# Other operand and other load to wait for in TensorE's filler matmuls, in a fused cross-attention and mixture-of-experts block

## The edit

The filler's moving operand moves from columns 0 to 255 of R (the constants and the first 95 columns of the identity) to the 256 columns that start where the constants end: the identity and the triangle. The wait for the constants' load ahead of the fillers becomes a wait for the triangle's. Each semaphore value is waited for once per engine; later requests for the same value cost no instruction. The stationary operand, shape, counts and destinations are the same.

```diff
         cst = alloc(161)
-        warm = R[:, 0:256]
+        warm = R[:, alloc.top:alloc.top + 256]
         ident, tri, ones = alloc(128), alloc(128), alloc(128)
...
             def keep_warm(count, key):
                 if count:
                     on.wait_ge(s.ld_id, 16)
-                    on.wait_ge(s.ld_cst, 16)
+                    on.wait_ge(s.ld_tri, 16)
                     on.wait_ge(*q_free(*key))
                 for k in range(count):
                     pe.matmul(q_bank(*key)[:, 0:256], ident, warm, start=True, stop=True)
```

## The program it belongs to

```python
def attention_part(x, ctx):                      # x is layer-normed already
    Q = (x @ Wq).reshape(B, T, 4, 32); K = (ctx @ Wk).reshape(B, G, 4, 32)
    scores = einsum('bthd,bghd->bhtg', Q, K) / sqrt(32)
    topv, topi = top_k(scores, 32)
    attn = scatter(softmax(topv), topi).mean(axis=heads)
    c_t = attn @ (ctx @ Wv) * text_mask
    h = layernorm(x) ; h = h * (1 + g * scale_in(c_t)) + g * shift_in(c_t)
    y = s4d(h)                                   # y = irfft(rfft(h) * Kf) + h * D_skip
    y = y * (1 + g * scale_out(c_t)) + g * shift_out(c_t)
    xt = x + y
    xt = xt + gelu(layernorm(xt) @ W1 + b1) @ W2 + b2
    return layernorm(xt)

def expert_part(x):                              # x is layer-normed already
    logits = x @ gate_w ; e = argmax(logits) ; xs = x * sigmoid(max(logits))
    return (silu(xs @ rt_gate[e]) * (xs @ rt_up[e])) @ rt_down[e] + shared_swiglu(x)

x = x + tanh(g_xattn[0]) * attention_part(norm(x), ctx)
x = x + tanh(g_ffn[0]) * expert_part(norm(x))
```

## Where the time went without the edit

| what | value |
|---|---|
| device time, median of 3 (range) | 1734.77 us (1733.64 to 1739.17) |
| the profiled execution: its time, its span | 1733.64 us, 1731.5 us |
| mean granted TensorE clock, share of full speed | 0.953 |
| busy: TensorE, VectorE, ScalarE, GpSimd | 1539.1, 1346.4, 1147.9, 1196.9 us |
| chain that ended last: PE, DVE, POOL, ACT, issue, DMA | 32%, 27%, 17%, 15%, 7%, 2% |
| granted clock at 0-10, 10-20, 20-30, 30-43 us | 1.00, 0.92, 0.50, 0.89 |
| granted clock at 43-86, 86-216, 216-400, 400-1600 us | 0.85, 0.92, 0.91, 0.97 |
| filler matmuls (L1770): count, busy us, median ns | 1118, 291.1, 379 |

### Its profile

One profiled execution on the slowest core, in us unless ns is written; L12 is line 12 of the kernel. 1 busy time (PEld: TensorE's weight loads), 2 busy tenths in 40 slices (PEclk: granted clock), 3 DMA queues, 4 the chain that ended last, 5 costly groups with the idle time before them and its releaser, 6 DMA issues.

```text
span 1731.5 us, 22439 instructions
## 1 busy us (share of the span) xinstructions
PE 1539.1 (89%) x7358; PEld 1139.6 (66%) x7369; DVE 1346.4 (78%) x2168; ACT 1147.9 (66%) x2101; POOL 1196.9 (69%) x1341
## 2 busy tenths in 40 slices
PE   5887868898988898899998999899989998999997
PEld 3555655565656665667686767676767776767796
DVE  7798899988989898878888888888888995112221
ACT  2588955786587659665887588758876687134442
POOL 1498766767867786788678876897689858633422
PEclk8899989989998999789999999999999999999999
DMA  7200121002101300223322232233132211842431
GB/s 217 68 4 4 52 73 31 13 25 63 36 12 33 72 19 15 59 64 80 95 73 71 67 95 55 71 83 98 49 77 64 86 32 39 265 145 94 90 50 22
DMA packets 97223, 115.27 MB, mean 67 GB/s; under 512 B 17840, under 2 KB 74168, under 8 KB 96964
## 3 DMA queue, kind: packets, MB, share of 16 engines
q1 hardware_dynamic: 85348, 100.32, 19.9%
q0 software_dynamic: 11760, 13.52, 5.1%
HBM read 75.48 MB, written 19.58 MB: 55 GB/s over the span
## 4 chain that ended last, share of the span: by engine, by line
PE 32%; DVE 27%; POOL 17%; ACT 15%; issue 7%; DMA 2%; SPq 0%; POOLq 0%; DVEq 0%; ACTq 0%
DVE R L1460 9%; DVE ZB L1464 6%; POOL ZB L773 4%; PE PS L2191 4%; DVE ZB L1456 3%; PE PS L2039 3%; PE PS L1770 3%; PE PS L2068 3%; ACT ZB L1049 3%; DVE R L1452 2%; ACT R L1055 2%; POOL ZB L775 2%; ACT R L1052 2%; PE PS L1820 2%; PE PS L2027 2%
## 5 line engine op out<-in xcount | busy, mean ns | idle before, releaser
L1460 DVE MAX8 R<-ZB 128x8 f32<-128x1024 f32 x384 | 471.0, 1227 | 10.9
L1464 DVE MATCH_REPLACE8 ZB<-R,ZB 128x1024 f32<-128x1024 f32 x256 | 309.4, 1209 | 0.0
L1770 PE MATMUL PS<-R 128*128 128x256 f32 x1118 | 291.1, 396 | 17.3 <-ACT R L1052 14.4
L773 POOL TENSOR_TENSOR ZB<-ZB 128x1024 f32<-128x1024 f32 x96 | 231.7, 2413 | 72.0 <-ACT ZB L1049 71.8
L1052 ACT ACTIVATE R<-PS 128x512 f32<-128x512 f32 (+6 forms) x404 | 173.7, 467 | 147.3 <-PE PS L2039 47.5
L1770 PEld LDWEIGHTS PS<-R 128*128 128x128 f32 x1118 | 212.1, 198 | 62.9 <-ACT R L1052 23.6
L775 POOL TENSOR_TENSOR ZB<-ZB 128x1024 f32<-128x1024 f32 x96 | 226.7, 2361 | 7.5
L1452 DVE MAX8 R<-PS 128x8 f32<-128x1024 f32 x128 | 155.8, 1217 | 8.2 <-PE PS L1793 8.2
L1456 DVE MATCH_REPLACE8 ZB<-R,PS 128x1024 f32<-128x1024 f32 x128 | 155.5, 1214 | 0.0
L1049 ACT ACTIVATE ZB<-ZB,R 128x1024 f32<-128x1024 f32 x128 | 147.1, 1149 | 4.2
L1049 ACT ACTIVATE R<-R 128x32 f32<-128x32 f32 (+2 forms) x356 | 96.6, 272 | 71.5 <-DVE R L1460 39.1
(11 more groups left out here) (256 smaller groups left out, 3150.3 us busy)
## 6 DMA issues: line engine op xcount, KB each, us to landing
ZR<-ZR SPq DMA_DIRECT2D x96, 128.0 KB
ZB<-in_L_ffn_rt_gate SPq DMA_DIRECT2D x21, 512.0 KB, 4.1
ZB<-in_L_ffn_rt_up SPq DMA_DIRECT2D x21, 512.0 KB, 5.0
ZB<-in_L_ffn_rt_down SPq DMA_DIRECT2D x21, 512.0 KB, 5.8
R<-in_x SPq DMA_DIRECT2D x16, 512.0 KB, 3.9
ZB<-in_ctx SPq DMA_DIRECT2D x8, 768.0 KB, 4.9
R<-xs_d SPq DMA_DIRECT2D x39, 128.5 KB, 2.1
out<-R SPq DMA_DIRECT2D x32, 128.0 KB, 3.5
```

The lines of the kernel that those rows point to most:

```text
L773: pool.tensor_tensor(e, e, w, ALU.mult).then_inc(s.g_att, 1)
L1460: vec.max(ml[:, 8 * r:8 * r + 8], w).then_inc(s_tk[n % 2], 1)
L1464: vec.match_replace(w, ml[:, 8 * r:8 * r + 8], w, NEG).then_inc(s_tk[n % 2], 1)
L1770: pe.matmul(q_bank(*key)[:, 0:256], ident, warm, start=True, stop=True)
```

## Forecast, written ahead of the run

The prediction took the chain through TensorE's two head fillers to set the end, with nothing behind taking up the shift. It summed 1734.8 + 8.6 (stall) + 0.3 (clock) = 1743.7 us, range 1738.5 to 1748.5.

## On the chip

New time over old: 1.0052, so slower.

| | before | after |
|---|---|---|
| device time, median of 20 (range) | 1733.3 us (1728.56 to 1743.03) | 1742.58 us (1735.62 to 1748.78) |
| the profiled execution: time, span | 1733.64 us, 1731.5 us | 1737.76 us, 1735.6 us |
| mean granted TensorE clock of it | 0.953 | 0.959 |
| busy TensorE, VectorE, ScalarE, GpSimd | 1539.1, 1346.4, 1147.9, 1196.9 us | 1535.6, 1350.4, 1146.9, 1195.9 us |

The ratio of the times is 1.0052, 95% interval [1.0037, 1.0066]: on 1733.3 us that is 6.4 to 11.4 us slower, and the medians differ by 9.28 us. In the two profiled executions no engine is busier by more than 4.0 us (VectorE), and TensorE is less busy, so added work doesn't make up the loss.

A forecast was written before the change was run, and what follows sets the result against it.

The forecast's parts named there:

- When the load lands: Triangle's load, queued behind c_f: issued at 12.60 us, takes 7.4 us, so there at 20.0 us.
- The size of the stall: TensorE at its first filler, head of the program: stands still from 11.36 us until the triangle lands, 8.6 us.
- The stall reaches the end: Fillers at 11.57 us lie on the chain that sets the end; all four engines shift together, adding 8.6 us.
- the rival that a later join takes the shift up: A join behind the start ends on an unmoved side: about 1735 us; within 0.3% had 0.14, all causes together.
- The fillers' data: Rival: fillers' new data or phase gets a slightly higher clock, about 1735 us; within 0.3% had 0.14, all causes together.
- The clock term: Fillers and transposes at the head: longer idling may drop TensorE's clock earlier, up to 1 us, taken as 0.3 us.

## Afterwards

### Why the prediction was right, and the one term that was wrong

The change gave TensorE's filler matmuls another operand and made the first of them wait for the load of the triangle instead of that of the small constants. It took 1742.58 us instead of 1733.3 us, ratio 1.0052 [1.0037, 1.0066]; predicted were 1743.7 us. **The main cause is that one wait**: the triangle landed at 19.5 us, TensorE, which runs its list in order, stood still for 8.81 us at the first filler, and everything behind it moved. With the wait alone changed and the old operand the kernel took 1742.78 us (ratio 1.0058 [1.0038, 1.0077]); with the change complete and the load issued at 3.07 us instead of 11.80 us the idle time was gone and it took 1736.04 us (1.0014 [0.9996, 1.0031]). The kernel before, measured beside these two, had 1734.13 us.

- **When the load lands.** The prediction took issue plus landing from the trace before, 12.60 + 7.4 = 20.0 us. Measured was 11.80 + 7.70 = 19.50 us. Right to within 0.5 us. The 64 KB's time grew with what was queued ahead: with the load moved ahead of the context's it landed 3.9 us after its issue, behind c_f (1 MB) 7.1 to 7.7 us in four traces, and moved back behind the FiLM weights, Wv and W1 10.3 us. The Trainium skill, page "DMA: Bandwidth & Descriptors", section "Queues, rings and completion order", says that on each DMA engine the descriptors are consumed in the order of the ring; these landing times agree.
- **The size of the stall.** Predicted were 8.6 us. The trace shows 8.81 us of idle time. Counted from the start of the context's transposes to VectorE's first copy, it is 13.56 - 10.46 = 3.10 us before and 21.96 - 9.71 = 12.25 us after, 9.15 us more. Right to within 0.6 us. Of the difference, 0.75 us is that the context's transposes started at 9.71 us and not at 10.46 us, which the stall swallows, 0.36 us goes the other way because the filler started at 19.64 us and not at 20.0 us, and 0.12 us is the stretch from the filler's start to the copy, 2.20 us before and 2.32 us after. The 9.15 us hold the 0.34 us by which the filler's own piece of the chain grew.
- **The stall reaches the end, in full within the intervals.** The prediction read this from the chain of waits, on which the filler stood. It called VectorE's piece at 13.78 us the one behind the filler; between the two the chain has the second four transposes of the context, the small transpose and VectorE's copy, which changes nothing, as they moved too. The medians differ by 9.28 us (interval 6.4 to 11.4 us) for those 9.15 us. With the wait alone changed, VectorE reached its 49th tile of scores 9.1 us and its last 8.95 us later than in the trace before, and the span was 9.1 us longer. Moving the load further back, to an idle time of 14.81 us, made the delay of the copy 27.68 - 9.43 - 3.10 = 15.15 us, and the loss 13.4 us (ratio 1.0088, whose interval is 11.8 to 18.6 us). The two kernels whose first filler didn't wait, by the early load or by leaving that filler out, have ratios of 1.0014 and 1.0006, with 1 inside both intervals. So the rival that a later join takes the shift up falls; that about a fifth of it is made up is not excluded by the intervals (11.8 of 15.15 us).
- **The fillers' data.** The other rival was that the new operand changes TensorE's speed or clock. The wait alone gives 1.0058, wait and operand together 1.0052; filler matmuls have a median of 379 ns before and 378 ns after. No effect of the operand was measured; one below about 0.3% stays open.
- **The clock term was wrong in its reasoning, and near the measured size by luck.** The prediction added 0.3 us because the longer idle time could make the clock, which it read as 0.92 from 10 to 20 us, fall earlier. The matmuls on the chain there ran at half speed before the change as well: the context's second four transposes took 1.06 us at 12.22 us and 0.60 us at 33.28 us in one trace, and the first projection pair (L1851, 128x512) took 2.05 us at 18.57 us before and 2.05 us at 26.97 us after. The clock did differ between the traces, but off the chain: the eight transposes of the filter's spectrum (L1915) behind VectorE's copy took 1.66 us before and 1.97 us after, against 1.09 us with the load issued early, so before the change the clock had risen during them and after it had not. That doesn't follow the stall, as they took 1.94 us without the first filler, where nothing stalled. From the copy to the first projection it is 5.01 us both before and after, so it cost nothing there. The 0.34 us that the chain did gain is the first filler's piece, 0.85 us before and 1.19 us after: before, it started 0.22 us ahead of the end of the transposes in front of it, and after the idle time nothing overlaps it. That the term's 0.3 us is near this says nothing for its reason.

### What to carry to other kernels

Before a semaphore is added or exchanged in an in-order engine, compare the landing time of its load with the moment at which the engine first asks for it, and look at what stands behind in that engine's list: work with no reader, such as a filler matmul, can hold up work that sets the end. Issuing the 64 KB load at the front of the queue took the wait away, and so did leaving out the first filler. A stall at the head of a program whose chain has no slack can reach the end at its full length: here the first copy came 9.15 us later and the medians rose by 9.28 us.

### What the runs showed beyond that

The granted clock of a stretch at the head isn't the speed of its matmuls. In the changed kernel the view by stretches gives 1.00 for 20 to 30 us,

```profile
20.00:30.00 10.00, 6.92 (x19) 3.57 (x18) 7.49 (x24) 3.08 (x7) 2.99 (x9) 1.00 0.93 229
```

but its timeline has the same two-row projection at half the speed in that stretch:

```profile
26.97 2.05 PE L1851 MATMUL PS<-R,ZB 128*128 128x512 f32 x2 [2.79 <-ACT R L1052]
...
43.21 1.10 PE L1851 MATMUL PS<-R,ZB 128*128 128x512 f32 x2 [1.61 <-ACT R L1052]
```

The kernel before has the same at 10.46 us: four transposes (L1837) took 1.12 us there and 0.60 us at 32.85 us, while the granted clock reads 1.00 until about 18.5 us. At the head of these traces the durations are the better witness of which of its two levels the clock is at.

The other surprise is how much one stretch differs between executions. From VectorE's pass over the 63rd tile of scores to that over the 64th, the traces give 20.46 us at a granted clock of 0.67 (before), 20.34 us at 0.67 (wait alone), 20.15 us at 0.72 (early load), 16.84 us at 0.87 (no first filler), 15.61 us at 0.90 (changed) and 15.59 us at 0.90 (late load). The longer and the shorter form both come with the stall and without it, and both with the new operand; the two traces with the old operand have only the long one, so a part of the operand in it is not shown and not excluded. The 4.85 us between the kernel before and the changed one are half of this change's effect in one place. The Trainium skill, page "TensorE: Matmul & The Clock Gate", section "Part 1: The HAM clock gate (the "warmup" mystery)", says that at the start of one and the same kernel the number of slow matmuls varies from run to run. These traces hold one execution of each kernel, so they show the difference between kernels whose work in the stretch is the same, and don't show what sets it.
